# An attention block on one core: the visit of the maximum tiles in front of the even score or behind it

## The diff under test

In rounds 0 to 6 of every phase TensorE issues the visit in front of the even score; in round 7 it stays behind it. The wait for `var_eps_done` moves in front of that score too.

```diff
                 for r in range(KT):
-                    score(b, p, 2 * r, start)
                     if p == 1 and r == 0 and not last:
                         pe.wait_ge(var_eps_done, b + 2)
                     if r < KT - 1 and has_next:
                         max_pass(g + 1, p + 1, r + 1)
+                    score(b, p, 2 * r, start)
                     if norm and r == KT - 1:
                         pe.wait_ge(gmean_copied, b + 2)
                     if r == KT - 1 and has_second:
```

## What the kernel has to compute

```python
def reference(x, gamma, beta, w_qkv, b_qkv, w_proj, b_proj):   # x: (16, 512, 32, 32) f32
    xf = x.reshape(16, 512, 1024)
    xn = group_norm(xf, gamma, beta)                  # 32 groups, eps 1e-5
    qkv = einsum('oc,bct->bot', w_qkv, xn) + b_qkv
    q, k, v = split(qkv, 3, axis=1)                   # 8 heads of 64 channels, q and k scaled by 64 ** -0.25
    w = softmax(einsum('bct,bcs->bts', q, k))         # 1024 x 1024 for each head
    h = einsum('bts,bcs->bct', w, v)
    h = einsum('oc,bct->bot', w_proj, h) + b_proj
    return (xn + h).reshape(16, 512, 32, 32)
```

## The kernel as it stood

| | before |
|---|---|
| median of 3 runs | 3324.82 us |
| profiled execution: its time / span in the profile | 3327.68 / 3325.8 us |
| mean granted TensorE clock | 0.998 |
| TensorE matmuls busy | 3295.2 us (99%) |
| VectorE / ScalarE / GpSimd busy | 79% / 75% / 50% |
| chain that ended last | PE 97%, DVE 1%, ACT 1% |
| `max_reduce` on VectorE (L736) | 512 times, 2284 ns each |
| matmul queue's waits for the exponential (L588 before L1039), the weight loads' with them | 21.6 us, 42 times |

### Its profile

How to read it: one execution, slowest core, us unless ns; L and a number is a source line. 1 busy time by engine, 2 the same in 40 slices (tenths; PEclk the granted TensorE clock), 3 DMA queues, 4 the chain that set the end, 5 groups by cost and what they waited for, 6 DMA issues and landing times.

```text
span 3325.8 us, 74120 instructions
## 1 busy us (share of the span) xinstructions
PE 3295.2 (99%) x30912; PEld 1755.5 (53%) x30912; DVE 2636.1 (79%) x2306; ACT 2480.5 (75%) x2771; POOL 1661.1 (50%) x1136
## 2 busy tenths in 40 slices
PE   8899999999999999999999999999999999999999
PEld 3455555555555555555555555555555555555555
DVE  8878778787787877878787787877878778787786
ACT  4777777777777777777777777777777777777786
POOL 0634646345373554635546365463644636446364
PEclk9999999999999999999999999999999999999999
DMA  4123232242322322313223232233222332232221
GB/s 140 27 52 97 61 87 66 51 112 47 86 77 43 109 59 76 85 41 99 65 74 83 57 85 64 75 81 77 68 61 80 74 88 60 58 93 63 63 65 65
DMA packets 250319, 242.09 MB, mean 73 GB/s; under 512 B 159360, under 2 KB 159360, under 8 KB 249984
## 3 DMA queue, kind: packets, MB, share of 16 engines
q1 hardware_dynamic: 249984, 237.36, 28.0%
HBM read 69.22 MB, written 33.55 MB: 31 GB/s over the span
## 4 chain that ended last, share of the span: by engine, by line
PE 97%; DVE 1%; ACT 1%; issue 1%; DMA 0%; SPq 0%; DVEq 0%; ACTq 0%
PE sc L1040 13%; PE sc L1039 13%; PE proj L945 13%; PE proj L947 13%; PE proj L946 13%; PE o_acc L1060 10%; PE side L1018 8%; PE o_acc L1066 7%; PE o_acc L1054 3%; PE o_acc L1056 2%; DVE max_all L736 0%; ACT p L588 0%; PE sc L945 0%; DVE pl L753 0%; PE sc L947 0%
## 5 line engine op out<-in xcount | busy, mean ns | idle before, releaser
L588 ACT ACTIVATE p<-sc 128x1024 f32<-128x1024 f32 x1024 | 1049.6, 1025 | 752.8 <-PE sc L1040 741.3
L450 POOL TENSOR_TENSOR pl<-p,ph 128x1024 f16<-128x1024 f32 x252 | 541.9, 2151 | 1476.9 <-ACT ph L595 1348.2
L736 DVE TENSOR_REDUCE max_all<-side 128x2 f32<-128x2048 f32 x512 | 1169.2, 2284 | 38.1 <-PE side L1018 38.0
L595 ACT ACTIVATE ph<-p 128x1024 f16<-128x1024 f32 x1024 | 1082.4, 1057 | 24.4
L753 DVE TENSOR_TENSOR pl<-p,ph 128x1024 f16<-128x1024 f32 x772 | 1034.1, 1340 | 17.1 <-ACT ph L595 17.0
L1039 PE MATMUL sc<-q_cross,k_cross 128*128 128x512 f16 x2048 | 777.7, 380 | 8.4 <-ACT p L588 8.4
L1040 PE MATMUL sc<-q_main,k_main 65*128 65x512 f16 x2048 | 779.9, 381 | 0.0
L1060 PE MATMUL o_acc<-v,ph 128*128 128x129 f16 x6144 | 575.7, 219 | 0.0
L710 DVE SCALAR_TENSOR_TENSOR nat_l<-proj,bq,nat_h 128x512 f16<-128x512 f32 x248 | 186.2, 751 | 356.8 <-ACT nat_h L567 353.0
L1066 PE MATMUL o_acc<-v,pl 128*128 128x65 f16 x8192 | 415.1, 193 | 0.5 <-DVE pl L753 0.2
L1054 PE MATMUL o_acc<-v,ph 128*128 128x65 f16 x2048 | 400.9, 196 | 0.0
(11 more groups left out here) (137 smaller groups left out, 3873.5 us busy)
## 6 DMA issues: line engine op xcount, KB each, us to landing
x_sb<-x SPq DMA_DIRECT2D x64, 512.0 KB, 5.7
stage<-x SPq DMA_DIRECT2D x120, 256.0 KB, 5.3
y<-stage SPq DMA_DIRECT2D x120, 256.0 KB, 2.0
q_cross<-nat_h SPq DMA_DIRECT2D x128, 128.0 KB, 2.3
q_cross<-nat_l SPq DMA_DIRECT2D x128, 128.0 KB, 2.3
k_cross<-nat_l SPq DMA_DIRECT2D x128, 128.0 KB, 2.4
k_cross<-nat_h SPq DMA_DIRECT2D x128, 128.0 KB, 2.3
q_main<-nat_h SPq DMA_DIRECT2D x128, 128.0 KB, 2.4
```

The source lines that it names most:

```text
L588: nc.scalar.activation(p32[:, s % 2, :, :], sc[:, :, :], ACT.Exp, scale=1.0 / MS).then_inc(exp_done, 1)
L595: nc.scalar.activation(ph[:, s % RING, :, :], p32[:, s % 2, :, :], ACT.Copy).then_inc(ph_done, 1)
L736: nc.vector.tensor_reduce(max_all[:, :, n], side[:, :, :, :].rearrange("p h k t -> p h (k t)"), axis=AX.X, op=ALU.max).then_inc(max_reduce ...
```

## A guess before measuring

TensorE, busy 99% of the span, was taken to bound the kernel. 3324.8 us plus 4.6 for the variance wait plus 7 for the last batch gave 3336.4; with 1 perhaps given back, 3335.5 us, range 3327 to 3341.

## Measured

New time over old: 1.004, so close to no change.

With the visit in front of the even score the kernel takes 3339.38 us (median of 6 runs, 3338.05 to 3340.22) against 3325.28 us before (6 runs beside it, the 3 of the table of before among them): 14.1 us more, a ratio of 1.004 (95% interval 1.0029 to 1.005).

The account below looks back on a forecast made before the run.

Parts of the forecast that it names:

- The visit costs 0.63 us wherever it stands between full-height matmuls: Price of the maximum tiles' visit on TensorE: 0.63 us, the same in its new place.
- the middle batches stay as they are: 15 batches keep their time, save at the variance wait, since both steps (3.5 and 2.9 us) exceed the 2.1 us needed.
- The wait for the variance: Phase 1, round 0 of 15 batches: the visit starts at about 1754.0 instead of 1753.65, 0.3 us each, 4.6 us.
- The last batch: Rounds 2 to 6 of phases 0 to 2: 0.56 us lost in 15 rounds, 8.4 us, taken as 7.
- The step's floor: Last batch, even to odd score: 1.07 us until the even exponential starts plus its own 1.02, about 2.13 us.
- The discount: Last batch: some of the 15 rounds wait already, so 7 us is taken instead of 8.4.
- Vanishing score waits elsewhere: Scattered score waits outside the two losing places vanish and may give 1 us back.
- The strongest way to the other side: Even score stops waiting for ScalarE in batch 0 and the last (waits about 20 us), VectorE answers the variance sooner: 3323 us.

## Looking back

### Why the prediction was right

The main cause: of the 14.1 us that the kernel became slower, 6.7, the largest single part, were lost in the last batch (162.30 to 169.01 us), because the visit of the maximum tiles no longer covers the exponential behind the even score there. In rounds 2 to 6 of its phases 0 to 2 no tile stands at the even step. TensorE then reaches the odd score too early and waits for the exponential: in the trace the step from even to odd score takes 2.16 us instead of 2.21, and the one from odd to even score, which has taken in the visit, 3.51 instead of 2.87. With the new order in the last batch alone the kernel took 7.7 us more than before. With the new order everywhere, the batch's tile halves moved to the even steps and ScalarE's copy of them moved along, that batch took 162.51 us and the kernel 3332.55 us, against 169.01 and 3339.38 with the change as it was made. The second part is the wait for the variance, 4.6 us. About 2 us of the 14.1 are placed by no trace.

- *The visit costs 0.63 us wherever it stands between full-height matmuls, and the middle batches stay as they are.* Right: 0.85 us from the matmul ahead of it to the one behind, before and after. With the old order kept only in the last batch and where the variance is awaited, the kernel took 1.0001 of the time of before (0.9992 to 1.0011) and a middle batch 204.88 us instead of 204.84, so the exchange of steps costs 0.04 us a batch.
- *The wait for the variance, so far covered by the even score, becomes bare: 0.3 us, 15 times, 4.6 us.* Right: with the old order restored at this place alone, a batch went from 205.19 back to 204.88 us, which is 0.31 us, 15 times 4.6 us. The trace shows 15 new waits for the variance, 4.4 us before the matmuls: 0.8 once in batch 0 and 0.26 in each of the others. The Trainium skill's page "TensorE: Matmul & The Clock Gate", section "The mechanism", says that matmuls start and end in program order; the trace agrees: the score, ready behind the visit, did not pass it (1754.60, then 1755.14).
- *The last batch: 0.56 us in 15 rounds, 8.4, less what those rounds wait already, so 7 us.* Right: 6.7 us in the trace. The step's floor was put at 2.13 us and is 2.16. A full loss is 5.67 - 5.08 = 0.59 us a round. The discount was taken without a row for it; the trace of before has one. In rounds 3 and 5 of phase 0 and round 3 of phase 1 the even step took 2.72, 2.41 and 2.76 us, because the even exponential itself waited for `pl`, and in two of the three TensorE then waited for that exponential:

```profile
3155.54 1.02 ACT L588 ACTIVATE p<-sc 128x1024 f32<-128x1024 f32 x1 [0.93 <-DVE pl L753]
...
3156.62 0.39 PE L1039 MATMUL sc<-q_cross,k_cross 128*128 128x512 f16 x1 [0.35 <-ACT p L588]
```

  After the change these steps take 2.16 us too, and ScalarE's waits for VectorE's `pl` in this batch, 4.1 us before, are gone. The count of 15 was too plain in one point. Round 6 in itself lost nothing (2.22 + 3.25 us became 2.16 + 3.31 in phase 0), since round 7's visit stays behind the even score and none moves into its odd half. In phases 0 and 1 it is the odd half of round 7 that takes in a visit instead, that of the next phase (2.87 to 3.50 us); phase 2 has no such visit, so four of its odd halves grew and not five.
- *Vanishing score waits elsewhere give 1 us back, sum 3335.5 us.* This term did not come. In batch 0 the waits of matmul queue and weight loads for the exponential stayed at 10.1 and 10.8 us, and batch 1 starts at no other time with the new order than with the old. That the two traces differ by 10.4 us where the sum said 10.7 is luck in part: the 10.4 hold 1.2 us from batch 0 that lie within what that start scatters by. The parts that the traces place are the variance (4.6), the last batch (6.7) and the exchange of steps (0.04 us a batch, 0.6), 11.9 us. The measured 3339.38 us lies 3.9 above the point, inside the range: 1.0 for the give-back, 0.5 for a kernel of before that took 3325.28 us where the sum began with 3324.8, 0.6 for the exchange, less 0.3 on the last batch, and 2.1 that stay open. They are of the size by which single runs of one kernel differ. The traces differ mostly before 210 us, in stretches of batch 0 at a granted clock of 0.68 to 0.86, which do not stand in the same places in each trace.
- *The strongest way to the other side: a longer step before the even score frees it of its waits for ScalarE in batch 0 and the last.* It did not come: the waits of matmul queue and weight loads for the exponential went from 21.6 to 35.5 us, and in the last batch's phases 0 to 2 from 5.5 to 17.3. In a round of the last batch with a tile at neither step (phase 2, round 0), the wait changes its place only (2.22 and 2.15 us become 2.16 and 2.22).

### What to carry to other kernels

When a score and its exponential share one buffer, every half of a round must be at least as long as score, exponential and signal together (here 2.16 us). Work that is moved from one half to the other costs next to nothing while both stay above that (0.04 us a batch here), and costs the shortfall where one falls below: so look for the irregular rounds, here the last batch's, before judging by the regular ones. An instruction between the producer of a small result and the wait for it is cover, and moving the wait ahead of it makes the small latency bare in every turn. When an experiment moves work to give cover back, look in its trace for the new wait it brings before its total is read as a verdict.

### What the runs showed of the hardware

At the change between the visit's 64-row matmuls and the 65- to 128-row ones around it, the next weight load does not run ahead. Between the latter the load starts as soon as the matmul ahead of it does, which is 0.2 us before its own matmul where the one ahead has 512 columns; around the visit it does not, wherever the visit stands. The weight loads of the kernel after:

```profile
1606.40 0.10 PEld L947 LDWEIGHTS proj<-xh,wq_l 128*128 128x128 f16 x1
1606.92 0.11 PEld L1018 LDWEIGHTS side<-nat_h 64*128 64x128 f16 x4 [0.42 <-issue]
1607.46 0.10 PEld L1039 LDWEIGHTS sc<-q_cross,k_cross 128*128 128x128 f16 x1 [0.42 <-issue]
```

The matmuls of these three start at 1606.62, 1606.93 and 1607.47: the first load is 0.22 us ahead, the other two 0.01. It goes with the neighbour and not with the instruction: the load for `o_acc` L1054, which waits for a semaphore in either kernel, started at 1607.75 with its matmul when it stood behind the visit, and at 1608.13, 0.22 us ahead of its matmul, when the score stood between. What holds the load back the traces do not show. This leaves about 0.1 us bare on each side of every visit (0.85 us, less 0.22 for the matmul ahead and 0.43 for four matmuls of which two run at a time, is 0.2). The order of the neighbours does not change it, so the change could neither gain nor lose here.
